# Moving a ranking stage of a graph kernel into the set-up and the first edge layer

**Profiler page.** The page is one execution under the profiler, slowest core; times in us unless marked ns, Lnnn a source line. Parts: engine busy times, 40 slices in busy tenths (PEclk is TensorE's granted clock), DMA queues, the critical chain, the costliest instruction groups (busy, mean ns, idle before and its releaser), DMA issues. The chain is left out here.

```text
span 2851.6 us, 54735 instructions
## 1 busy us (share of the span) xinstructions
PE 2080.5 (73%) x10815; PEld 1517.6 (53%) x10816; DVE 1801.7 (63%) x7582; ACT 1376.8 (48%) x5068; POOL 1392.3 (49%) x1408
## 2 busy tenths in 40 slices
PE   5434443447998999999999972567666666778998
PEld 2232322335665677777677761344444444447998
DVE  6645455565002999998999951455555555566877
ACT  1000000003444788888888963555554333205888
POOL 0288888830000255555555666888887554100111
PEclk8656666655555999999999975666667777675555
DMA  7744334420001355555555542334444333227998
GB/s 291 248 69 72 69 68 73 67 30 14 1 1 42 101 161 152 151 153 151 150 154 156 159 123 60 78 86 104 105 111 105 95 96 97 71 73 218 310 311 268
DMA packets 314062, 345.23 MB, mean 121 GB/s; under 512 B 85446, under 2 KB 228173, under 8 KB 312077
## 3 DMA queue, kind: packets, MB, share of 16 engines
q1 hardware_dynamic: 207037, 240.91, 28.0%
q0 software_dynamic: 52928, 63.19, 11.7%
q10 hardware_dynamic: 53904, 39.21, 4.6%
HBM read 186.11 MB, written 157.06 MB: 120 GB/s over the span
## 5 line engine op out<-in xcount | busy, mean ns | idle before, releaser
L1225 POOL DMA_INDIRECT rec<-up_edge_s,up_put x392 | 409.8, 1045 | 366.2 <-issue 275.2
L1512 POOL DMA_INDIRECT l_raw<-node_msg,l_raw x392 | 406.2, 1036 | 113.1 <-issue 105.0
L1669 ACT ACTIVATE l_msgs<-l_raw,l_inv_len 128x193 f32<-128x193 f32 x392 | 146.5, 445 | 410.7 <-POOL l_inv_len L1520 173.5
L360 PE MATMUL ps_sum<-l_taken,l_marks 128*128 128x128 bf16 x1080 | 118.9, 308 | 278.6 <-DMA l_taken<-child_proj,l_take 278.6
L1619 PE MATMUL ps_b<-l_msgs,l_hots 128*128 x392 | 169.9, 530 | 207.4 <-DVE l_sums L1555 206.3
L360 PEld LDWEIGHTS ps_sum<-l_taken,l_marks 128*128 128x128 bf16 x1080 | 110.6, 145 | 295.1 <-issue 246.8
L390 POOL DMA_INDIRECT sum<-l_combined,l_put x144 | 233.0, 1618 | 44.9 <-issue 37.6
L371 ACT COPY l_combined<-ps_sum 128x512 f32<-128x512 f32 x36 | 21.1, 586 | 462.5 <-PE ps_sum L360 376.5
L1619 PEld LDWEIGHTS ps_b<-l_msgs,l_hots 128*128 128x128 f32 x392 | 86.8, 273 | 285.7 <-issue 285.6
L379 POOL DMA_INDIRECT l_taken<-child_proj,l_take x148 | 155.4, 1050 | 156.7 <-DVE l_take L713 111.9
L1619 PE MATMUL ps_a<-l_msgs,l_hots 128*128 x392 | 153.8, 488 | 76.1 <-DVE l_hots L1545 45.7
(11 more groups left out here) (298 smaller groups left out, 5706.6 us busy)
## 6 DMA issues: line engine op xcount, KB each, us to landing
sum<-l_sums SPq DMA_DIRECT2D x98, 388.0 KB
out_s_s<-sum SPq DMA_DIRECT2D x98, 388.0 KB, 4.9
node_msg<-up_msg_s SPq DMA_DIRECT2D x98, 258.0 KB
sum<-zeros_big ACTq DMA_DIRECT2D x14, 1792.0 KB, 8.8
up_x_s<-in_x SPq DMA_DIRECT2D x98, 256.0 KB, 3.2
up_s_s<-sum SPq DMA_DIRECT2D x98, 256.0 KB
out<-out_res_s SPq DMA_DIRECT2D x98, 256.0 KB, 3.8
up_edge_s<-in_edges SPq DMA_DIRECT2D x98, 132.0 KB, 3.3
```

The source lines that it names most:

```text
L360: ins = nc.tensor.matmul(ps_sum[u.c2][:, to * D:(to + 1) * D], marks[:, u.c2, SQ[b] + to * P:SQ[b] + (to + 1) * P], rows[:, u.c, b, part * ...
L1225: nc.gpsimd.indirect_dma_start(rec[:, :], bass.IndirectOffsetOnAxis(ap=put[:, u.c4, k:k + 1], axis=0), edge_s[:, u.c4, k * RW:(k + 1) * RW ...
L1512: nc.gpsimd.indirect_dma_start(raw[:, u.c, k, 0:TW], None, node_msg[:, :], bass.IndirectOffsetOnAxis(ap=raw[:, u.c, k, TW + EC:TW + EC + 1 ...
L1669: nc.scalar.activation(msgs[:, (u.c * G + k) * MW:(u.c * G + k) * MW + TW + EC], raw[:, u.c, k, 0:TW + EC], ACT.Copy, scale=inv_len[:, u.c ...
```

**Starting point.**

| what | value |
|---|---|
| time, median of 3 | 2849.67 us (2848.82 to 2853.7) |
| profiled execution, its own time | 2853.59 us |
| its span in the profile | 2851.6 us |
| PE / PEld busy | 73% / 53% |
| DVE / ACT / POOL busy | 63% / 48% / 49% |
| mean granted TensorE clock | 0.707 of full |

**Reference program.**

```python
def _L0_gnn_ref(x_parent, x_child, src, dst, W1, b1, W2, b2, Wu, bu, gamma, beta):
    h = jax.nn.relu(x_parent[src] @ W1 + b1)
    pred = h @ W2 + b2
    res = x_child[dst] - pred                  # dst is clipped to the 6250 child rows
    ssum = jax.ops.segment_sum(res, src, num_segments=n_parent)
    cnt = jax.ops.segment_sum(jnp.ones_like(src, jnp.float32), src, num_segments=n_parent)
    agg = ssum / jnp.maximum(cnt, 1.0)[:, None]
    y = x_parent + (agg @ Wu + bu)
    ...                                        # layer norm of y
def _L1_gnn_ref(x, edge_index, edge_attr, W, b):
    row, col = (edge_index[0], edge_index[1])
    msg = l2_normalize(jnp.concatenate([x[row], edge_attr], axis=1), axis=1)
    sums = jax.ops.segment_sum(msg, col, num_segments=n_nodes)
    ...
    return l2_normalize(agg @ W.T + b, axis=1)
x = x + _L0_gnn_ref(h, L0_gnn_x_child, src, dst, ...)
x = x + _L1_gnn_ref(h, edge_index, edge_attr_64, L1_gnn_W, L1_gnn_b)
```

**Modification.** The ranking stage no longer exists as a stage. The one-hot counts per key are taken in set-up, 56 tiles with each child chunk. The prefix sums are taken in the first turn of the first edge layer. Each of the next seven turns ranks 14 units, in four pieces of 4, 3, 4 and 3 behind the turn's four units of edges. The high keys come as rows from HBM, broadcast over 49 partitions and compared with the partition's number, in place of TensorE's transposes and ScalarE's copies of them. ScalarE copies the finished ranks out of one PSUM bank, from which VectorE picks. Units that are only counted are dealt out anew: two with each chunk, six in the first turn and in each of the seven. The plan of layer 1 is computed behind the loop. The edge layer has at least nine turns now; with these inputs it had nine before. The core of the diff:

```diff
-FIRST_TURNS = 2
+SIDES, OU = 7, 7
+FIRST_TURNS = SIDES + 2
 TERMS = 2 * G + 1
 FAR = 2.0 ** 100
 CHUNKS = CT // CCHUNK
-assert (TURNS + CHUNKS) * UNROLL <= MORE
+SET_REST, TURN_REST, SIDE_REST = 2, 6, 6
+SIDE_UNITS = UNITS // SIDES
+SIDE_PARTS = ((0, 4), (4, 7), (7, 11), (11, 14))
+REST_PARTS = ((0, 2), (2, 3), (3, 5), (5, 6))
+FIRST_SIDE_REST = CHUNKS * SET_REST + TURN_REST
+REST = FIRST_SIDE_REST + SIDES * SIDE_REST
...
-def run_edge_turns(eng, step, lead, edge_turns):
+def run_edge_turns(eng, step, lead, edge_turns, opening=None, side=None):
 
 
     for r in range(-lead, UNROLL):
         step(Unit(r, r % UNROLL, r // UNROLL, UNROLL, MORE))
-    with eng.Fori(1, edge_turns) as n:
+        if opening and r >= 0:
+            opening(r)
+    if side:
+        with eng.Fori(1, SIDES + 1) as n:
+            for c in range(UNROLL):
+                step(Unit(n * UNROLL + c, c, n, UNROLL, MORE))
+                side(n, c)
+    with eng.Fori(SIDES + 1 if side else 1, edge_turns) as n:
...
+                def tile_hots(c, slot):
+                    if due(c - 1):
+                        dve.wait_ge(counted, c - 1)
+                    tiles = bass.ds(c * HOT, HOT)
+                    nc.vector.tensor_tensor(
+                        hot_lo[:, slot, :, :], iota_lo[:, :].unsqueeze(1).broadcast_to([P, HOT, LO]),
+                        lo_b[:, tiles].unsqueeze(2).broadcast_to([P, HOT, LO]), ALU.is_equal)
+                    nc.vector.tensor_tensor(
+                        hot_hi[:, slot, :, :], iota_hi[:, :].unsqueeze(1).broadcast_to([P, HOT, HI]),
+                        hi_b[:, tiles].unsqueeze(2).broadcast_to([P, HOT, HI]), ALU.is_equal).then_inc(hi_hot, 1)
...
-                    rest_hots(dve, turns + c, c, 0, onehot_p, onehot_t)
-                    rest_hots(dve, turns + c, c, 1, onehot_p, onehot_t)
+                    tile_hots(c, slot)
...
+                    if due(c - 1):
+                        pe.wait_ge(count_out, c - 1)
+                    pe.wait_ge(hi_hot, c + 1)
+                    for t in range(HOT):
+                        ins = nc.tensor.matmul(tile_banks[slot][0:HI, t * LO:(t + 1) * LO], hot_hi[:, slot, t, :],
+                                               hot_lo[:, slot, t, :], start=True, stop=True)
+                    ins.then_inc(counted, 1)
+                    for k in range(SET_REST):
+                        rest_counts(pe, c * SET_REST + k, k, onehot_p, onehot_t)
...
+                    act.wait_ge(counted, c + 1)
+                    act.nop(nofuse=True)
+                    nc.scalar.copy(counts[:, :, bass.ds(c * HOT, HOT)], tile_banks[slot][0:HI, 0:HOT * LO].rearrange(
+                        "h (t l) -> h l t", l=LO)).then_inc(count_out, 1)
...
+                def opening(r):
...
+
+                def side(n, c):
+                    if c % 2 == 0:
+                        b = c // 2
+                        sp.wait_ge(ranked, n * SIDE_UNITS + b * OU - OU)
+                        sp.dma_start(hi_t[:, b, :], high_rows[bass.ds(n * SIDE_UNITS + (b * OU - SIDE_UNITS), OU), :]
+                                     .rearrange("u e -> (u e)").partition_broadcast(HI)).then_inc(hi_in[b], 16)
+
+                run_edge_turns(sp, step, 4, turns, opening, side)
+                sp.wait_ge(plan, 6)
+                sp.dma_start(turn_rows[:, :], turn_col[:, :]).then_inc(reached_out, 16)
+                sp.wait_ge(reached_out, 16)
+                sp.dma_start(flat(turn_row[:, :, :]), turn_rows[:, :].rearrange(
+                    "p c -> (p c)").partition_broadcast(P)).then_inc(reached_in, 16)
...
+                def opening(r):
+                    if r == 0:
+                        dve.wait_ge(order_consts, 4)
+                        nc.vector.tensor_tensor_scan(
+                            first[:, 1:LO * TILES + 1], no_counts[:, :].broadcast_to([HI, LO * TILES]),
+                            counts[:, :, :].rearrange("h l t -> h (l t)"), 0.0, ALU.add, ALU.add).then_inc(summed, 1)
+                    if r == 1:
+                        dve.wait_ge(offset_ready, 1)
+                        nc.vector.tensor_copy(offset[:, :], spot_bank[0:HI, 0:1]).then_inc(row_step, 1)
+                        dve.wait_ge(summed, 1)
+                        dve.wait_ge(row_step, 1)
+                        nc.vector.tensor_scalar(first_i[:, :, :].rearrange("h l t -> h (l t)"),
+                                                first[:, 0:LO * TILES], offset[:, 0:1], None,
+                                                ALU.add).then_inc(placed, 1)
+                    if r == 2:
...
+                    for q in range(*REST_PARTS[r]):
+                        rest_hots(dve, turns, CHUNKS * SET_REST + q, q % 2, rest_hot_p, rest_hot_t)
+
+                def pick(n, b):
+                    at = n * (2 * BATCH) + (b * BATCH - BATCH)
+                    dve.wait_ge(spot_out, n * 2 + b)
+                    nc.vector.tensor_tensor(spots[:, b, :, :, :], spots[:, b, :, :, :],
+                                            lo_t[:, b, :, :].unsqueeze(2).broadcast_to([P, BATCH, 2, LO]),
+                                            ALU.mult).then_inc(spot_step, 1)
+                    dve.wait_ge(spot_step, n * 2 + b)
+                    dve.nop(nofuse=True)
+                    nc.vector.reduce_sum(row_f[:, bass.ds(at, BATCH)] if not isinstance(at, int) else
+                                         row_f[:, at:at + BATCH],
+                                         spots[:, b, :, :, :].rearrange("p t a l -> p t (a l)"),
+                                         mybir.AxisListType.X).then_inc(picked, 1)
+
+                def side(n, c):
+                    b = c // 2
+                    if c % 2 == 0:
+                        dve.wait_ge(hi_in[b], n * 16)
+                        dve.nop(nofuse=True)
+                        nc.vector.tensor_tensor(
+                            lo_t[:, b, :, :], iota_lo[:, :].unsqueeze(1).broadcast_to([P, BATCH, LO]),
+                            lo_b[:, bass.ds(n * (2 * BATCH) + (b * BATCH - 2 * BATCH), BATCH)].unsqueeze(2)
+                            .broadcast_to([P, BATCH, LO]), ALU.is_equal)
+                        nc.vector.tensor_scalar(hi_t[:, b, :], hi_t[:, b, :], high_no[:, 0:1], None,
+                                                ALU.is_equal).then_inc(hi_ready, 1)
+                    if c == 1:
+                        pick(n - 1, 1)
+                    if c == 3:
+                        pick(n, 0)
+                    for q in range(*REST_PARTS[c]):
+                        rest_hots(dve, turns, n * SIDE_REST + (q + FIRST_SIDE_REST - SIDE_REST), q % 2,
+                                  rest_hot_p, rest_hot_t)
+
...
+                run_edge_turns(dve, step, 3, turns, opening, side)
...
+                pick(SIDES, 1)
+                dve.wait_ge(picked, 2 * SIDES + 2)
+                nc.vector.tensor_copy(row_i[:, 0, :], row_f[:, BATCH:]).then_inc(row_step, 1)
+                dve.wait_ge(row_step, 4)
...
+                def opening(r):
+                    if r == 0:
+                        pe.wait_ge(order_consts, 4)
+                        pe.wait_ge(summed, 1)
+                        nc.tensor.matmul(spot_bank[0:HI, 0:1], strict[:, :], first[:, LO * TILES:LO * TILES + 1],
+                                         start=True, stop=True).then_inc(offset_ready, 1)
+                    for q in range(*REST_PARTS[r]):
+                        rest_counts(pe, CHUNKS * SET_REST + q, q % 2, rest_hot_p, rest_hot_t)
+
+                def same(n, i):
+                    bank = same_banks[i % 2]
+                    pe.wait_ge(masked, n * SIDE_UNITS + (i + 1 - SIDE_UNITS))
+                    nc.tensor.matmul(bank[:, :], ident_b[:, :], flat(later[:, :, :]), start=True, stop=False)
                     for k in range(G):
-                        ins = nc.tensor.transpose(
-                            turn_banks[u % 2][:, :].bitcast(BF16)[0:HI, k * P:(k + 1) * P],
-                            hot_hi[:, u * G + k, :], ident_b[:, :])
-                    ins.then_inc(turned, 1)
-
...
+                        at = (i % OU) * UNIT + k * P
+                        of = hi_t[:, i // OU, at:at + P]
                         ins = nc.tensor.matmul(bank[:, k * P:(k + 1) * P], of, of, start=False, stop=(k == G - 1))
                     ins.then_inc(same_ready, 1)
 
...
+                def rank(n, i):
+                    b = i // OU
+                    if i % OU == 0:
+                        pe.wait_ge(spot_out, n * 2 + (b - 1))
+                        pe.wait_ge(base_ready, n * 2 + (b - 1))
+                    pe.wait_ge(masked, n * SIDE_UNITS + (i + 3 - SIDE_UNITS))
                     for k in range(G):
-                        t = u * G + k
-                        at = spot_banks[u // OU % 2][:, (t % (OU * G)) * 2 * LO:(t % (OU * G) + 1) * 2 * LO]
-                        nc.tensor.matmul(at, hi_t[:, u % 4, k * P:(k + 1) * P],
```

(115 more changed lines are left out.)

491 lines of the change are left out of this document (185 added, 306 removed).

**Outcome.** The kernel now needs 9.4% less time.

The changed kernel takes 2582.72 us (median of 4, 2581.36 to 2582.88) against 2849.3 us: a ratio of 0.906 with a 95% interval of 0.9045 to 0.9076, or 267 us less. The span falls by 270.7 us, from 2851.6 to 2580.9 us. The page of the kernel after: span, busy shares and three engines and the clock in 40 slices.

A forecast was written before the change was run, and what follows sets the result against it. The prediction took TensorE to limit the old ranking stage and, after the change, the edge turns with rank work. Its terms, -291 + 70 + 10 + 28 - 10 = -193 us, gave 2657 us, range 2600 to 2715.

The forecast's parts named there:

- Faster, since the stage goes: Ranking stage, 612 to 903 us of the span: deleting it saves some 291 us; kernel faster, chance 0.94.
- The cost of the rank work in the loop: Seven turns of the first edge layer: each grows from 43 to 53 us, 10 us a turn, 70 us in all.
- TensorE becomes the limit: Seven edge turns with rank work: TensorE needs 49 us a turn and sets the pace, 53 us with waits.
- The plan of layer 1, 28 us behind the loop: Behind the edge loop: the plan, hidden behind TensorE before, stands open with its store and reload, about 28 us.
- 291 + 10 - 28 = 273: Last unit's sums to node update: stage deleted 291 us, extra counting turn gone 10 us, plan added 28 us.
- Set-up unchanged: Set-up before the edge layer: bound by its transfers, it keeps its length.
- The opening turn, 10 us: First turn of the edge layer: it gets the scan and the placing, about 10 us more.

**Why the prediction was wrong in size and right in kind.**

**Faster, since the stage goes: right.** The kernel fell from 2849 to 2583 us; 2657 us, with 2600 to 2715 as the range, had been forecast. The main cause of the outcome is that the first edge layer's loop waits for GpSimd, which issues its gathers and scatters back to back, 0.3 us apart, and leaves TensorE idle for 31 of the 52.65 us of each turn (four units of 512 edges), so the ranking costs next to nothing there. With the same rank work put behind the loop instead of into it the kernel took 2791.3 us: the place is worth 208 of the 267 us, some 16 of them for VectorE's plan of layer 1, which moved with it.

**The cost of the rank work in the loop: the step that failed.** The prediction took a turn to be 43 us, as long as a window in which GpSimd is busy for 35 us, let TensorE's work rise to 49 us and so past it, and charged 10 us a turn, 70 us in seven. Measured were 15 us in seven turns, 52.65 to 54.80 us each. Its turn was too short: the window held 27 of the 32 gathers and scatters of a turn, and 118 of the 152 matmuls, and the prediction raised TensorE's time to that of 152 matmuls without making the turn longer. Over seven whole turns the trace has 1062 matmuls, 152 a turn, so hardly any record was missing. What the 43 us leave out is the idle time that the profile lists beside the durations: 26.5 us before 87 gathers and 25.9 us before 85 scatters, 0.3 us an instruction. Sixteen gathers of 1.05 us and sixteen scatters of 1.62 us are 42.7 us without these gaps and 52.3 us with them. An idle share of 19% on GpSimd looked like slack and was part of the cost of each instruction.

**"TensorE becomes the limit": wrong.** The forecast of 53 us for a turn with rank work was close to the measured 54.80 us by luck: a turn without it was 52.65 us and not 43. This is 55 of the 78 us by which the saving in the span was missed (193 forecast, 270.7 measured). TensorE's time was about 45 us of the turn, not 49: the rank matmuls had been priced at the 0.147 us of the old stage, where the granted clock was 0.50, and in the loop it was 0.70. When the matmuls that find equal keys were issued twice, 13 to 14 us more of TensorE's time a turn, the turn grew by 4.0 us only, to 58.83 us, where TensorE was busy all the time; when GpSimd was given three gathers a unit instead of four, the turn fell to 51.14 us though TensorE's work was unchanged. In the changed kernel GpSimd is the limit, and TensorE has 9 to 10 us of slack.

**What the ranking does cost in the loop.** The gathers rose from 1048 to 1151 ns; 112 of them in seven turns are 11.5 of the 15 us. Without the counting of the count-only units (its VectorE and TensorE instructions) they took 1092 ns and a turn 53.04 us; with the rank pieces behind the loop 1044 ns and 52.1 us. The cost is thus that GpSimd is slowed by what runs beside it. The traces point to VectorE's share of it. Counted over the seven turns of the changed kernel, the 15 gathers that ran beside the new comparison of 49 x 3584 high keys had a mean of 1435 ns. The 19 gathers of the kernel before beside which VectorE did nothing took 948 ns. TensorE's share seems small: with TensorE busy all the time, a gather and a scatter together took 2.73 us on average, against 2.78 in the changed kernel. No run took VectorE's work away alone.

**The plan of layer 1, 28 us behind the loop: wrong.** VectorE had done its part for the last units while GpSimd still had eight scatters to issue, so it began the plan at 612.4 us, and of the plan only some 6.5 us came after the end of the last scatter (637.3 us); the node update began at 644.2 us. Work put behind the loop in VectorE's program isn't behind the loop in time. Between the last unit's sums and the node update the time fell by 305.4 us; forecast were 291 + 10 - 28 = 273. These 32 us are the second part of the miss; some 21 of them are the plan's, and the rest is the loop's own tail, where the closing of the edge counts, too, now runs beside the scatters.

**Set-up unchanged: wrong.** It grew by 9.8 us to the first unit's sums. Three parts show in the trace: the first chunk's copy starts 2.8 us later, the seven chunks take 4.4 us more, and 2.6 us come behind them. No run isolates which of the new instructions does it. **The opening turn, 10 us: about right in number.** It grew by 13.5 us. In it four of GpSimd's transfers, each beside a long VectorE instruction of the prefix sum or the placing, took 11.5 us more than their medians (last section); the prediction named the work and not this way of costing time. The last three units took 2.1 us more, and the node update and layer 1, which the change doesn't touch, 5.7 us less. With these, 55 + 32 - 10 - 3.5 - 2 + 6 make up the 78 us.

**The clock** in the loop was 0.66 before and 0.70 after. The change of clock isn't needed for the result; no run varied it alone.

**What to carry to other kernels.**

When an engine's busy share looks like 80%, add the gap before each of its instructions to its duration before calling the rest slack: a queue that runs back to back with a fixed gap is full. Work for another engine is then nearly free in that loop up to the idle time of that engine, here 31 of 52.65 us a turn on TensorE. And take the length of a loop turn from the starts of an instruction that runs once a unit, not from a window chosen by hand: when a window holds fewer records than the code issues in a turn, first suspect the window.

**What the runs showed of the hardware.**

An indirect transfer's issue on GpSimd took up to four times as long beside some VectorE instructions. In the changed kernel's opening turn a scatter took 6.39 us (1.59 in the median) beside a prefix sum, another took 3.98 us beside two integer `tensor_scalar` of 1.78 us, and a gather 4.11 us (1.04 in the median) beside two casts of 1.78 us; near the end a scatter took 4.30 us beside a `tensor_tensor` of 3.02 us and one of 1.78 us behind it. Three of the stretches:

```profile
137.46 6.67 DVE L873 TENSOR_TENSOR_SCAN order_scratch<-order_no_counts,order_scratch 49x3136 f32<-49x3136 f32 x1
...
139.19 6.39 POOL L401 DMA_INDIRECT sum<-l_combined,l_put  x1 [1.74 <-issue]
```

```profile
161.06 3.98 POOL L401 DMA_INDIRECT sum<-l_combined,l_put  x1 [0.30 <-issue]
...
161.44 1.77 DVE L886 TENSOR_SCALAR order_scratch<-order_starts_s 49x3136 int32<-49x3136 int32 x1
163.14 1.78 DVE L888 TENSOR_SCALAR order_scratch<-order_starts_s 49x3136 int32<-49x3136 int32 x1
```

```profile
614.27 3.02 DVE L944 TENSOR_TENSOR order_scratch<-order_step_f,order_step_of 128x2744 f32<-128x2744 f32 x1
614.49 4.30 POOL L401 DMA_INDIRECT sum<-l_combined,l_put  x1 [0.30 <-issue]
```

It isn't a chance of one trace. In the traces of the changed kernel and its five variants, whichever transfer lay beside the prefix sum took 5.3 to 7.6 us, a scatter in four of them and a gather in two. In the five in which a scatter lay beside the 3.02 us `tensor_tensor` it took 3.4 to 4.3 us. With the rank work and the plan behind the loop no transfer lay beside it, and GpSimd's last eight transfers took 1.9 us or less. In the kernel before, which has none of these long instructions in that layer, no gather or scatter took over 2.01 us. Directly behind the third stretch a scatter ran beside a `tensor_reduce` of 3.01 us and took 1.57 us, no longer than usual.

The Trainium skill's page "SBUF — State Buffer", section "Who interferes with whom", says that `tensor_scalar`, copies and casts in their two-port modes take a port pair that GpSimd shares for the whole instruction, so that GpSimd can't write the descriptors of its transfers; the second stretch agrees, with 3.98 us against 1.59 us. The same section puts down to inference that a `tensor_tensor` with two SBUF inputs takes only the pair's read side and leaves descriptors alone. The third stretch shows that such an instruction doesn't leave an indirect scatter alone: the one that began 0.22 us into it took 4.30 us. Its row numbers lie in an SBUF tile (`l_put`), so reading them may be what was held up, and not the descriptors; no run tells the two apart.

Matmuls have no one price either. Where the matmuls that find equal keys were issued twice, five of them (one that writes 512 columns and four that write 128) took 0.64 us from start to start in a stretch with a granted clock of 1.00 (403.49 to 404.13 us), and 1.05 us in one with 0.50 (407.93 to 408.98 us): 0.13 and 0.21 us each. Matmuls that write 16 or 8 columns took about 0.12 us each there, from start to start. The unrolled ranking stage, where 8 of 17 a unit are of that kind, had a mean of 0.147 us at 0.50; such a mean holds for its own mix and clock alone.
